# The plane index moved to the innermost dimension of a recurrence's products, bank, coefficients and masked values

## The chip, the cores and the metric

One Trainium2 chip, one NeuronCore. The metric is the device time of one execution in microseconds (us); the median of several runs counts. All data are float32.

## The reference

Four blocks follow one another, each added to its input and layer-normalised: a gated delta-rule attention, a low-rank feed-forward block, a second delta-rule attention (with a short convolution) and a filter in the frequency domain. The input is x of shape (16, 256, 128). The change touches only the first block. It has 16 heads of size 8 and one state S of 8 x 8 for each batch entry and head; over the 256 time steps it runs

```python
def step(S, inp):
    qt, kt, vt, at, gft = inp
    bs1 = jnp.einsum('bhk,bhkv->bhv', kt, S)
    S1 = S + at[..., :, None] * bs1[..., None, :]
    S2 = jnp.exp(gft)[..., None] * S1
    bs2 = jnp.einsum('bhk,bhkv->bhv', kt, S2)
    S3 = S2 + at[..., :, None] * bs2[..., None, :] + kt[..., :, None] * vt[..., None, :]
    o = jnp.einsum('bhk,bhkv->bhv', qt, S3)
    return (S3, o)
```

Only part of the outputs is used afterwards: the last third of a stack in which o stands in every third place, that is o of 86 of the time steps, from step 170 on.

## The kernel before

The 128 partitions hold (head, k), 16 x 8. The state lies as S[h] of 128 x 64 (8 batch entries x 8 values of v) for each of two chains h, which split the 16 batch entries. Two time steps are taken in one: S' is the sum over five planes of a coefficient times something, where four of the planes need a sum over k (done by TensorE with the block matrix sum8) and the fifth is S times a factor. There are 128 double steps, in 8 chunks of 16; with two chains a chunk has 32 half-steps, called slots.

In each half-step, for one chain h:

- VectorE (DVE) multiplies S with coefficients of two planes into T[h] (function times, L635), GpSimd (POOL) does two more planes of T[h] (L487) and the fifth plane of Y[h] (L493). From chunk 5 on POOL also makes the query products qs (L491) between these two.
- TensorE (PE) puts the masked values vm through sum8 into the planes 2 and 3 of the bank (L1173, the V matmul), then all four planes of T[h] on top (L1177, the T matmul). Both matmuls show as two instructions each.
- DVE multiplies the four planes in the bank with B into Y[h] (function outer, L640), and sums the five planes of Y[h] into S[h] (function update, L646).

DVE's order is written out: times of chain 0, outer of chain 1, a coefficient operation, update of chain 1, times of chain 1, outer of chain 0, a coefficient operation, update of chain 0. So each chain's round trip through POOL and PE runs while DVE is at the other chain. Every product, matmul, outer and update waits on semaphores for its inputs.

Between these operations the engines compute the coefficients A, B, X, qp and the masked values vm of the next chunk, one operation at a fixed slot: PE small matmuls in slots 0 to 13, 19, 20, 24 to 27 and (with queries) 29 and 30; DVE in slots 8, 9, 14, 18, 21 to 24 and 27 to 30 (slot 31 with queries); POOL in slots 15, 16, 18, 20, 24 (26, 28 and 31 with queries). ScalarE (ACT) fills vm (L921, eight masked copies a chunk) and copies half of A (L923) and of B (L925); POOL writes the other half of A (slot 18, L453), DVE the other half of B (slot 30, L622). From the middle of chunk 5 on PE also issues one "pick" matmul a half-step, which sums query products into the outputs; its moving operand is read at a step of 8 elements.

After the recurrence come the gate, the output projection and the other blocks, in a software pipeline over pairs of batch entries (from about 500 us to the end). One of their operations is a reduce of 1024 elements to 16 sums (L781), another a triangular inverse, whose step j works on rows of 15 - j elements (L750, L753).

## Time and profile before

| | |
|---|---|
| median of 3 runs | 1062.1 us |
| the runs | 1062.1, 1053.01, 1062.82 us |
| span of the profiled execution | 1050.9 us |
| mean granted TensorE clock | 0.878 of full speed |
| busy: PE, DVE, ACT, POOL | 833.1, 746.4, 314.8, 364.9 us |
| first and last reduce of the recurrence start at | 47.9 and 499.7 us |

The span runs from the first to the last instruction; the profile gives no separate time for that execution, so the fastest of the runs, 1053.01 us, stands 2.1 us above it. Busy time is an average over stages with different limits, and the ends of matmuls are modelled, so for PE the distance between starts says more than the busy time. In the views below, a line of a timeline has the start in us, the duration in us, the engine, the source line, the operation, output and inputs, and in brackets how long the engine had been idle before it and what ended that.

### The profile page before, as it was taken

How to read it: one execution, taken by the hardware profiler on the slowest of the kernel's cores; microseconds unless marked ns; L12 is line 12 of the kernel's file. 1: busy time of each engine (PE TensorE's matmuls, PEld its weight loads, DVE VectorE, ACT ScalarE, POOL GpSimd, SP SyncE). 2: the span in 40 equal slices, each digit the busy share in tenths (PEclk: the TensorE clock that was granted, in tenths of full speed). 3: DMA queues.
4: the chain of work that ended last, by engine and by line, in shares of the span. 5: the costliest groups of instructions: out<-in, count | busy, mean ns of one | idle time of the engine just before them, and what ended most of it. 6: DMA issues, size and time to landing. Idle time of an engine off the chain costs nothing.

```text
span 1050.9 us, 14018 instructions
## 1 busy us (share of the span) xinstructions
PE 833.1 (79%) x4718; PEld 654.3 (62%) x4718; DVE 746.4 (71%) x1931; ACT 314.8 (30%) x462; POOL 364.9 (35%) x723
## 2 busy tenths in 40 slices
PE   2686868786878789899746788889898989879585
PEld 2565656565656677767534556777777676757473
DVE  1499998999999998989333765776766676656442
ACT  1550513324242415000233334334342423312110
POOL 0355554646566876777100211111111111010000
PEclk9788998899989989899867999989998999969575
DMA  5000000000000000000000000000000001000100
GB/s 182 1 1 0 1 2 1 0 0 0 1 1 1 0 1 1 1 1 1 1 1 0 1 11 6 6 6 17 6 16 4 16 1 20 2 19 2 19 11 11
DMA packets 25233, 9.74 MB, mean 9 GB/s; under 512 B 19521, under 2 KB 24722, under 8 KB 24914
## 3 DMA queue, kind: packets, MB, share of 16 engines
q1 hardware_dynamic: 25170, 8.99, 3.5%
q8 instruction: 29, 0.48, 0.2%
q14 instruction: 34, 0.28, 0.1%
HBM read 5.83 MB, written 3.15 MB: 9 GB/s over the span
## 4 chain that ended last, share of the span: by engine, by line
PE 24%; issue 20%; DVE 16%; POOL 5%; ACT 2%; DMA 1%; SPq 1%; POOLq 0%; DVEq 0%
PE bank L1073 18%; PE bank L1177 3%; DVE S L646 2%; DVE work L714 2%; DVE Y L640 1%; POOL rstdF L517 1%; POOL rn L524 1%; DVE work L857 1%; DVE T L635 1%; PE bank L1173 1%; DVE work L753 1%; DVE work L750 1%; POOL T L487 1%; DVE work L691 1%; DVE work L766 1%
## 5 line engine op out<-in xcount | busy, mean ns | idle before, releaser
L1177 PE MATMUL bank<-T,C 128*128 128x256 f32 x512 | 188.7, 454 | 85.5 <-POOL T L487 78.1
L1073 PE MATMUL bank<-work 128*128 128x128 f32 (+4 forms) x1280 | 158.7, 300 | 45.3 <-DVE work L775 12.0
L487 POOL TENSOR_TENSOR T<-S,work 128x128 f32<-128x128 f32 x256 | 128.4, 502 | 170.7 <-DVE S L646 167.7
L646 DVE TENSOR_REDUCE S<-Y 128x64 f32<-128x320 f32 x257 | 180.8, 704 | 5.8
L1073 PEld LDWEIGHTS bank<-work 128*128 128x128 f32 (+2 forms) x1280 | 134.6, 188 | 80.8 <-issue 21.2
L1177 PEld LDWEIGHTS bank<-T,C 128*128 128x128 f32 x512 | 84.2, 207 | 117.3 <-POOL T L487 111.0
L1073 PE MATMUL bank<-work,C 128*128 128x128 f32 (+4 forms) x548 | 134.8, 375 | 14.1 <-DVE work L598 4.5
L640 DVE TENSOR_TENSOR Y<-bank,work 128x256 f32<-128x256 f32 x257 | 107.5, 418 | 15.4 <-PE bank L1177 14.5
L1073 PEld LDWEIGHTS bank<-work,C 128*128 128x128 f32 (+1 forms) x548 | 95.5, 219 | 35.6 <-issue 8.3
L1173 PE MATMUL bank<-work,C 128*128 128x128 f32 x512 | 111.0, 301 | 0.0
L1173 PEld LDWEIGHTS bank<-work,C 128*128 128x128 f32 x512 | 98.7, 212 | 13.2 <-issue 2.9
L635 DVE TENSOR_TENSOR T<-S,work 128x128 f32<-128x128 f32 x256 | 90.6, 354 | 12.0 <-issue 2.7
L517 POOL TENSOR_TENSOR rstdB<-vepsB,halfpow 128x4 f32<-128x4 f32 x16 | 16.1, 1008 | 233.3 <-DVE vepsB L709 233.3
L493 POOL TENSOR_TENSOR Y<-S,work 128x64 f32<-128x64 f32 x256 | 79.5, 311 | 0.0
L517 POOL TENSOR_TENSOR rstdF<-vepsF,halfpow 128x4 f32<-128x4 f32 x16 | 16.9, 1054 | 140.5 <-DVE vepsF L709 140.5
L921 ACT ACTIVATE work<-work,C 128x512 f32<-128x512 f32 x64 | 64.9, 1194 | 0.0
L1073 PE MATMUL bank<-W,work 128*128 128x128 f32 (+1 forms) x256 | 53.3, 324 | 10.1 <-ACT work L988 8.1
L1073 PE MATMUL bank<-C,work 128*128 128x128 f32 (+2 forms) x320 | 57.1, 280 | 1.0 <-ACT work L898 1.0
L524 POOL TENSOR_TENSOR rn<-n2m,halfpow 128x16 f32<-128x16 f32 x8 | 23.2, 2900 | 99.5 <-DVE n2m L783 99.5
L1073 PEld LDWEIGHTS bank<-W,work 128*128 128x128 f32 x256 | 42.9, 209 | 16.9 <-issue 8.4
L1073 PEld LDWEIGHTS bank<-C,work 128*128 128x128 f32 x320 | 50.3, 209 | 2.5 <-ACT work L898 1.3
L703 DVE BATCH_NORM_STATS2 statB<-bank 128x6 f32<-128x128 f32 x64 | 14.2, 285 | 41.0 <-PE bank L1073 41.0
(170 smaller groups left out, 1241.9 us busy)
## 6 DMA issues: line engine op xcount, KB each, us to landing
xtb<-in_xT_dram SPq DMA_DIRECT2D x1, 2048.0 KB
out_dram<-work SPq DMA_DIRECT2D x8, 256.0 KB, 2.3
C<-in_consts_dram SPq DMA_DIRECT2D x1, 1600.0 KB
blocks<-work SPq DMA_DIRECT2D x64, 8.0 KB, 1.5
work<-blocks SPq DMA_DIRECT2D x64, 8.0 KB, 1.7
W<-in_mats_dram SPq DMA_DIRECT2D x1, 832.0 KB
work<-blocks SPq DMA_DIRECT2D x8, 64.0 KB, 2.1
blocks<-work SPq DMA_DIRECT2D x8, 64.0 KB, 2.0
```

Of the source, the lines that this page charges most:

```text
L487: pool.tensor_tensor(T[h][:, 2:4], S[h][:].unsqueeze(1).to_broadcast([P, 2, BH, D0]), A[p][:, dd, 2:4, bs].unsqueeze(3).to_broadcast([P, 2 ...
L493: pool.tensor_tensor(Y[h][:, 4], S[h][:], X[p][:, dd, bs].unsqueeze(2).to_broadcast([P, BH, D0]), ALU.mult).then_inc(y_ready[h], 1)
L517: pool.tensor_tensor(rstd[st][:], veps[st][:], halfpow[:, 0:TILES].unsqueeze(2), ALU.pow).then_inc(ln_pow[st], 1)
L524: pool.tensor_tensor(rn[:], n2m[:], halfpow[:], ALU.pow).then_inc(G["rn_ready"], 1)
L635: v.tensor_tensor(T[h][:, 0:2], S[h][:].unsqueeze(1).to_broadcast([P, 2, BH, D0]), A[p][:, dd, 0:2, BH * h:BH * h + BH].unsqueeze(3).to_br ...
L640: v.tensor_tensor(Y[h][:, 0:4], bank[h][:, 0:4 * BH * D0].rearrange("p (y b v) -> p y b v", y=4, v=D0), B[p][:, dd, :, BH * h:BH * h + BH] ...
L646: v.tensor_reduce(S[h][:], Y[h][:].rearrange("p j b v -> p b v j"), AX.X, ALU.add).then_inc(s_ready[h], 1)
L714: v.tensor_scalar(dst[:, a, :], src[:, a * P:(a + 1) * P], mv[st][:, a, 0:1], rstd[st][:, a, :], ALU.subtract, ALU.mult).then_inc(ln_out[s ...
L921: a.activation(vm[p][:, :, :, r], vc, ACT.Copy, scale=K("rowmask")[:, r:r + 1]).then_inc(vm_act, 1)
L1073: return pe.matmul(o, w, x, start=start, stop=stop)
L1173: nc.tensor.matmul(bank[h][:, 2 * BH * D0:4 * BH * D0], K("sum8"), vm[p][:, 2 * dd:2 * dd + 2, bs, :].rearrange("p t b v -> p t (b v)"), s ...
L1177: nc.tensor.matmul(bank[h][:, 0:4 * BH * D0], K("sum8"), T[h][:].rearrange("p y b v -> p (y b v)"), start=False, stop=True, skip_group_che ...
```

## The change

All tensors of the recurrence that carry a plane index get it as their last dimension: T from (4, 8, 8) to (8, 8, 4) with the plane last, Y from (5, 8, 8) to (8, 8, 5), the bank of PSUM likewise, A and B from (16, 4, 16) to (16, 16, 4), and vm from (32, 16, 8) to (16, 16, 8, 2), the two time steps of a double step last. The number of instructions, their sizes, their order and the semaphores are the same; the access patterns differ:

- update reads 320 neighbours instead of elements 64 apart;
- times and outer on DVE run with the plane innermost (runs of 2 and 4);
- POOL's product keeps its order, plane outermost, and so writes at a step of 4 elements; its fifth plane writes at a step of 5;
- the V matmul reads one run of 128 and writes pairs at a step of 4 elements in the bank; the T matmul writes 256 neighbours as before;
- the writers of A and B (ACT, POOL, DVE) write at a step of 4 elements where they wrote runs of 16;
- ACT's masked copies write at a step of 16 elements, in pairs of passes over time, where they wrote at a step of 8.

```diff
-        A, B, X, qp = ([carve(*shape) for _ in range(2)] for shape in (
-            (DS, 4, NB), (DS, 4, NB), (DS, NB), (CHUNK + 1, NB)))
+            (DS, NB, 4), (DS, NB, 4), (DS, NB), (CHUNK + 1, NB)))
...
-        vm = [carve(CHUNK, NB, D0) for _ in range(2)]
+        vm = [carve(DS, NB, D0, 2) for _ in range(2)]
         S = [sb(f"S{h}", [P, BH, D0]) for h in range(CHAINS)]
-        T = [sb(f"T{h}", [P, 4, BH, D0]) for h in range(CHAINS)]
-        Y = [sb(f"Y{h}", [P, 5, BH, D0]) for h in range(CHAINS)]
+        T = [sb(f"T{h}", [P, BH, D0, 4]) for h in range(CHAINS)]
+        Y = [sb(f"Y{h}", [P, BH, D0, 5]) for h in range(CHAINS)]
...
-                    pool.tensor_tensor(A[p][:, :, 1::2, :].rearrange("p d y b -> p y d b"), nkm[:, 1:3, 1::2, :],
+                    pool.tensor_tensor(A[p][:, :, :, 1::2].rearrange("p d b y -> p y d b"), nkm[:, 1:3, 1::2, :],
...
-                        pool.tensor_tensor(T[h][:, 2:4], S[h][:].unsqueeze(1).to_broadcast([P, 2, BH, D0]),
-                                           A[p][:, dd, 2:4, bs].unsqueeze(3).to_broadcast([P, 2, BH, D0]), ALU.mult).then_inc(t_ready[h], 1)
+                        pool.tensor_tensor(T[h][:, :, :, 2:4].rearrange("p b v y -> p y b v"), S[h][:].unsqueeze(1).to_broadcast([P, 2, BH, D0]),
+                                           A[p][:, dd, bs, 2:4].rearrange("p b y -> p y b").unsqueeze(3).to_broadcast([P, 2, BH, D0]),
+                                           ALU.mult).then_inc(t_ready[h], 1)
...
-                        pool.tensor_tensor(Y[h][:, 4], S[h][:], X[p][:, dd, bs].unsqueeze(2).to_broadcast([P, BH, D0]),
+                        pool.tensor_tensor(Y[h][:, :, :, 4], S[h][:], X[p][:, dd, bs].unsqueeze(2).to_broadcast([P, BH, D0]),
...
-                    v.tensor_tensor(B[p][:, :, 0::2, :].rearrange("p d y b -> p y d b"), e1, e2, ALU.add).then_inc(b_ready, 1)
+                    v.tensor_tensor(B[p][:, :, :, 0::2].rearrange("p d b y -> p y d b"), e1, e2, ALU.add).then_inc(b_ready, 1)
...
-                v.tensor_tensor(T[h][:, 0:2], S[h][:].unsqueeze(1).to_broadcast([P, 2, BH, D0]),
-                                A[p][:, dd, 0:2, BH * h:BH * h + BH].unsqueeze(3).to_broadcast([P, 2, BH, D0]), ALU.mult).then_inc(t_ready[h], 1)
+                v.tensor_tensor(T[h][:, :, :, 0:2], S[h][:].unsqueeze(3).to_broadcast([P, BH, D0, 2]),
+                                A[p][:, dd, BH * h:BH * h + BH, 0:2].unsqueeze(2).to_broadcast([P, BH, D0, 2]), ALU.mult).then_inc(t_ready[h], 1)
...
-                v.tensor_tensor(Y[h][:, 0:4], bank[h][:, 0:4 * BH * D0].rearrange("p (y b v) -> p y b v", y=4, v=D0),
-                                B[p][:, dd, :, BH * h:BH * h + BH].unsqueeze(3).to_broadcast([P, 4, BH, D0]),
+                v.tensor_tensor(Y[h][:, :, :, 0:4], bank[h][:, 0:4 * BH * D0].rearrange("p (b v y) -> p b v y", y=4, v=D0),
+                                B[p][:, dd, BH * h:BH * h + BH, :].unsqueeze(2).to_broadcast([P, BH, D0, 4]),
...
-                v.tensor_reduce(S[h][:], Y[h][:].rearrange("p j b v -> p b v j"), AX.X, ALU.add).then_inc(s_ready[h], 1)
+                v.tensor_reduce(S[h][:], Y[h][:], AX.X, ALU.add).then_inc(s_ready[h], 1)
...
-                    a.activation(vm[p][:, :, :, r], vc, ACT.Copy, scale=K("rowmask")[:, r:r + 1]).then_inc(vm_act, 1)
+                    a.activation(vm[p][:, :, :, r, :].rearrange("p d b t -> p d t b"), vc.rearrange("p (d t) b -> p d t b", t=2), ACT.Copy, scale=K("rowmask")[:, r:r + 1]).then_inc(vm_act, 1)
...
-                        nc.tensor.matmul(bank[h][:, 2 * BH * D0:4 * BH * D0], K("sum8"),
-                                         vm[p][:, 2 * dd:2 * dd + 2, bs, :].rearrange("p t b v -> p t (b v)"),
+                        nc.tensor.matmul(bank[h][:, 0:4 * BH * D0].rearrange("p (n y) -> p n y", y=4)[:, :, 2:4], K("sum8"),
+                                         vm[p][:, dd, bs, :, :].rearrange("p b v t -> p (b v) t"),
...
-                        nc.tensor.matmul(bank[h][:, 0:4 * BH * D0], K("sum8"), T[h][:].rearrange("p y b v -> p (y b v)"),
+                        nc.tensor.matmul(bank[h][:, 0:4 * BH * D0], K("sum8"), T[h][:].rearrange("p b v y -> p (b v y)"),
```

ACT's copies into A and B change in the same way as the writes of POOL and DVE.

## Rows read from the trace of the kernel before

**Rows 1.** Stretches, one chunk each: busy us (count) by engine, clock, DMA.
```profile
160.30:215.80 55.50, 43.43 (x213) 34.06 (x213) 51.87 (x110) 17.81 (x22) 30.08 (x69) 0.87 0.00 0
...
385.90:450.40 64.50, 57.18 (x292) 48.63 (x292) 56.20 (x110) 18.88 (x28) 47.10 (x106) 0.90 0.00 1
450.40:499.70 49.30, 48.13 (x202) 34.83 (x202) 43.18 (x96) 4.12 (x10) 35.62 (x96) 0.97 0.00 1
```

**Rows 2.** Source line 646, the reduce: ns min/median/max, first and last start.
```profile
L646 DVE TENSOR_REDUCE S<-Y x257: 606/705/747, 47.9 to 499.7; 128x64 f32<-128x320 f32 x129
```

**Rows 3.** Timeline of one plain half-step in chunk 2.
```profile
168.12 0.70 DVE L646 TENSOR_REDUCE S<-Y 128x64 f32<-128x320 f32 x1
...
168.86 0.29 DVE L635 TENSOR_TENSOR T<-S,work 128x128 f32<-128x128 f32 x1
168.91 0.51 POOL L487 TENSOR_TENSOR T<-S,work 128x128 f32<-128x128 f32 x1 [0.63 <-DVE S L646]
169.07 0.42 DVE L640 TENSOR_TENSOR Y<-bank,work 128x256 f32<-128x256 f32 x1
...
169.47 0.70 PE L1177 MATMUL bank<-T,C 128*128 128x256 f32 x2 [0.48 <-POOL T L487]
169.52 0.70 DVE L646 TENSOR_REDUCE S<-Y 128x64 f32<-128x320 f32 x1
```

**Rows 4.** Groups of instructions on POOL up to 500 us: busy us, mean ns, idle.
```profile
L493 POOL TENSOR_TENSOR Y<-S,work 128x64 f32<-128x64 f32 x256 | 79.5, 311 | 0.0
L491 POOL TENSOR_TENSOR work<-S,work 128x128 f32<-128x128 f32 x96 | 38.5, 401 | 0.0
```

**Rows 5.** Timeline, a half-step with a coefficient operation on POOL.
```profile
184.17 1.28 POOL L446 TENSOR_TENSOR work<-work 128x512 f32<-128x512 f32 x1
...
184.83 0.77 DVE L635 TENSOR_TENSOR T<-S,work 128x128 f32<-128x128 f32 x1
```

**Rows 6.** Timeline, T matmuls of two successive half-steps, slots 12 and 13.
```profile
178.85 0.60 PE L1177 MATMUL bank<-T,C 128*128 128x256 f32 x2
...
180.34 0.60 PE L1177 MATMUL bank<-T,C 128*128 128x256 f32 x2
```

**Rows 7.** Timeline, T matmuls of chunk 6; pick, V, T and POOL's product of chunk 7.
```profile
391.88 0.60 PE L1177 MATMUL bank<-T,C 128*128 128x256 f32 x2
...
393.45 0.60 PE L1177 MATMUL bank<-T,C 128*128 128x256 f32 x2
...
468.36 0.62 PE L1073 MATMUL bank<-work,C 128*128 128x128 f32 x2
...
468.80 0.40 PE L1173 MATMUL bank<-work,C 128*128 128x128 f32 x2
...
469.04 0.60 PE L1177 MATMUL bank<-T,C 128*128 128x256 f32 x2
...
471.21 0.51 POOL L487 TENSOR_TENSOR T<-S,work 128x128 f32<-128x128 f32 x1 [0.28 <-DVE S L646]
```

**Rows 8.** Groups on DVE by form: reduce of neighbours, rows 15 and 14, pairs, column.
```profile
L781 DVE TENSOR_REDUCE n<-work 128x16 f32<-128x1024 f32 x8 | 9.6, 1205 | 8.6 <-ACT work L1031 8.6
...
L753 DVE TENSOR_TENSOR work<-work 64x64 f32<-64x64 f32 x1 | 0.2, 218 | 0.0
...
L753 DVE TENSOR_TENSOR work<-work 64x28 f32<-64x28 f32 x1 | 0.2, 179 | 0.0
...
L753 DVE TENSOR_TENSOR work<-work 64x15 f32<-64x15 f32 x1 | 0.2, 167 | 0.0
...
L753 DVE TENSOR_TENSOR work<-work 64x28 f32<-64x28 f32 x1 | 0.2, 180 | 0.0
L753 DVE TENSOR_TENSOR work<-work 64x15 f32<-64x15 f32 x1 | 0.2, 177 | 0.0
```

**Rows 9.** Groups on ACT: the masked copy, and a copy of the same size.
```profile
L921 ACT ACTIVATE work<-work,C 128x512 f32<-128x512 f32 x64 | 64.9, 1194 | 0.0
...
L914 ACT ACTIVATE work<-work 128x512 f32<-128x512 f32 x8 | 5.0, 630 | 0.3
```

More of the change, by code:

```diff
@@ L155, in carve @@
             assert taken[0] <= WORK
-            names = "abcd"[:len(shape)]
+            names = "abcde"[:len(shape)]
             return v if len(shape) == 1 else v.rearrange(
@@ L195, in layers_kernel @@
         assert CHUNK >= GATE_T
-        vm = [carve(CHUNK, NB, D0) for _ in range(2)]
+        vm = [carve(DS, NB, D0, 2) for _ in range(2)]
         S = [sb(f"S{h}", [P, BH, D0]) for h in range(CHAINS)]
-        T = [sb(f"T{h}", [P, 4, BH, D0]) for h in range(CHAINS)]
-        Y = [sb(f"Y{h}", [P, 5, BH, D0]) for h in range(CHAINS)]
+        T = [sb(f"T{h}", [P, BH, D0, 4]) for h in range(CHAINS)]
+        Y = [sb(f"Y{h}", [P, BH, D0, 5]) for h in range(CHAINS)]
         f1s = sb("f1s", [D0, CN])
-        yn = vm[1].rearrange("p t b v -> p (t b v)").rearrange("p (b t) -> p b t", t=NT)
+        yn = vm[1].rearrange("p d b v t -> p (d b v t)").rearrange("p (b t) -> p b t", t=NT)
         assert CHUNK * NB * D0 == NB * NT
@@ L920, in coefficients @@
                         o_take(2)
-                    a.activation(vm[p][:, :, :, r], vc, ACT.Copy, scale=K("rowmask")[:, r:r + 1]).then_inc(vm_act, 1)
+                    a.activation(vm[p][:, :, :, r, :].rearrange("p d b t -> p d t b"), vc.rearrange("p (d t) b -> p d t b", t=2), ACT.Copy, scale=K("rowmask")[:, r:r + 1]).then_inc(vm_act, 1)
                 a.wait_ge(m_ready, s + 1)
-                a.activation(A[p][:, :, 0::2, :].rearrange("p d y b -> p y d b"), nkm[:, 1:3, 0::2, :], ACT.Copy).then_inc(ab_act, 1)
+                a.activation(A[p][:, :, :, 0::2].rearrange("p d b y -> p y d b"), nkm[:, 1:3, 0::2, :], ACT.Copy).then_inc(ab_act, 1)
                 a.wait_ge(n_ready, s + 1)
-                a.activation(B[p][:, :, 1::2, :].rearrange("p d y b -> p y d b"), nkm[:, 0:2, 1::2, :], ACT.Copy).then_inc(ab_act, 1)
+                a.activation(B[p][:, :, :, 1::2].rearrange("p d b y -> p y d b"), nkm[:, 0:2, 1::2, :], ACT.Copy).then_inc(ab_act, 1)
                 o_take(3)
```

## The prediction, made before the change was built

> **What bounds the kernel now.** I first cut the span into stages. The recurrence runs in eight chunks of 32 half-steps; a half-step is one product/outer/sum round of one of the two chains. Its reduces start at 47.9 us and the last of the 257 at 499.7 us [rows 2], so it is 452 of the 1050.9 us. Nothing before or after it is touched, except that the first chunk's coefficients are written in the new order. The stage view of single chunks shows VectorE (DVE) busy 51.9 of 55.5 us in chunk 2, while TensorE (PE) and GpSimd (POOL) have air; in chunk 6 PE is busy 57.2 of 64.5 us, and in chunk 7 48.1 of 49.3 [rows 1]. So the early chunks are DVE's, and the late ones are contested.
>
> Next I read the timeline of one plain half-step [rows 3]. From reduce start to the next product is 0.74 us, product to outer 0.21, outer to the next reduce 0.45: 1.40 us, with DVE never idle. The other limit is the loop of one chain, which has two half-steps to come round: reduce end to POOL's product 0.09, that product 0.51, 0.05 to the matmul, 0.70 for it, some 0.05 to the outer (the gap between POOL's end and PE's start is that long), 0.45, reduce 0.70: 2.55 us, or 1.27 a half-step. The chain's slack is thus only 0.13 us a half-step.
>
> I then sorted the 256 distances between successive reduce starts (first and last start in [rows 2]):
> - 98 are plain, 1.30 to 1.45 us: 63 in chunks 0 to 4, 10 in chunk 5, 1 in chunk 6, 24 in chunk 7.
> - 34 in chunks 0 to 4 (1.88 to 2.01 us) hold one of DVE's own 512-element coefficient operations; 12 in chunks 5 and 6 (near 2.12) do so beside a fuller POOL queue.
> - about 28, four a chunk in seven chunks, are POOL's: one of its coefficient operations of 1.28 us stands between two products, and DVE's product, which reads two SBUF operands, takes 0.77 us beside it [rows 5].
> - In the rest PE issues back to back: around slots 11 to 13 its T matmuls start 1.49 us apart [rows 6], and in chunk 6, with two coefficient matmuls and one pick a half-step, 1.57 [rows 7].
>
> **What the change does, part by part.**
>
> The reduce. It reads 320 elements, each 256 bytes from the one before, in 705 ns [rows 2]. The only other reduce reads 1024 neighbours in 1205 ns [rows 8]. At VectorE's pace of about 1.04 ns an element (the 49 elements between the 15- and the 64-element forms cost that; the forms with 28 stand between), the latter has 138 ns of fixed cost, so 320 neighbours would take 138 + 333 = 471 ns. The excess of 234 ns is 0.73 ns an element read. The small triangular operations show the same price directly: 15 elements in one row take 167 ns, the same 15 down a column 177 ns, 10 ns for 14 steps or 0.7 ns each; 28 elements as rows of 14 take 179, as pairs 180 [rows 8]. So the excess is what single-element strides cost, pairs already cost nothing, and the reduce falls by 0.23 us. Other bound: 0, if the 64 short sums and not the stride are what costs; 1205 ns leaves little room for that, but it has 16 sums only.
>
> Outer and product on DVE. Their innermost runs become 4 and 2; by the pair rows 0 extra. Upper bound by the column price, 0.09 us on the product. I take 0.
>
> The V matmul. It reads one run of 128 instead of two of 64 and writes pairs at a step of 16 bytes into the bank. No row shows a stepped PSUM write. Bounds: 0, and a doubling, which the pick shows for a moving operand read at a step of 32 bytes: 0.44 us from its start to the next against 0.24 for V [rows 7]. I take 0, since the pairs on DVE are nearest in form. The Trainium skill, PSUM — Partial Sum Buffer, section Specifications (TRN2), says that any non-contiguous pattern slows matmuls significantly; here that would be the doubling, a rival below. No row before the change shows it.
>
> POOL. Its product now writes each element 16 bytes from the last, its fifth plane 20 bytes. No POOL row has such a write. Bounds: 0, and ScalarE's (ACT's) masked copies, which write at 32 bytes: 1194 ns against 630 for the same size written in a run, 1.10 ns an element [rows 9], so 0.14 us on the product and 0.07 on the fifth plane. POOL already spends (401 - 311)/64 = 1.4 ns an element on plain runs [rows 4]; the strided reduce's whole pace is (705 - 138)/320 = 1.77 ns. If the stride only sets a floor to the pace, POOL loses the difference, 0.37 ns, or 0.05 us on 128 elements. I take 0.04 on the product, 0.02 on the plane, 0.16 on the 512-element coefficient write. The Trainium skill, GPSIMD Engine Reference, Performance pitfalls for Q7 kernels, prices reads at a step above 8 bytes at 2.9 cycles instead of 1.9; were it so for writes, my estimate from the page is 0.11 us on the product (128 cycles at its 1.2 GHz), and the total below would be near 1047.
>
> DVE's own coefficient write (slot 30) becomes a column write of 512: 0.7 x 512 = 0.35 us, seven times on the path. ACT's two coefficient copies go from 630 toward 1194 ns, and its masked copies step 64 bytes instead of 32. ACT is busy 17.8 of 55.5 us in chunk 2 [rows 1] and nothing needs these before the next chunk, so 0; were that cover gone, 1.1 us a chunk.
>
> No wait is added or moved; semaphores and issue order stay. What is late next: DVE's half-step becomes 1.17, the chain's loop (2.55 - 0.23 + 0.04)/2 = 1.18, PE with coefficients or with a pick 1.57 - 0.44 = 1.13, POOL with its query product, which idles 0.28 of a half-step in chunk 7 [rows 7], 1.41 - 0.28 + 0.06 = 1.19. All four limits lie within 0.06 us of each other, so no more than 0.22 can be had, and in chunk 7 some 0.2.
>
> **The sum.** Gains: 98 plain half-steps x 0.22 = 21.6, less 0.5 for POOL in chunk 7; 34 x 0.23 = 7.9; 12 x 0.12 = 1.4 (half, PE being close); ten half-steps a little above 1.45 with small DVE work 1.2. None in POOL's 28 or in PE's. Together 31.6 us. Costs: POOL's 28 x 0.06 = 1.7, its coefficient write 7 x 0.16 = 1.1, DVE's 2.4, the first chunk's serial coefficients 0.8: 6.0. Net 25.6, say 26 us. The profiled execution goes from a span of 1050.9 to about 1025. The runs shown lie 2.1 to 11.9 us above that span; from their median, 1062.1 - 26 = 1036 us. With POOL's cost at 0 it is some 30 us (1032); a run from the faster end of the spread before, 1053, would come to 1024.
>
> **Rivals.**
> - The reduce does not speed up: its price is by sum, not stride. For it: no reduce with short contiguous sums is in the trace. Against it: the column rows give 0.7 ns where the reduce needs 0.73. Then only the costs remain: 1068 us.
> - V doubles. PE then needs 1.13 + 0.22 = 1.35 where it has coefficients or picks (some 25 plain half-steps of chunks 0 to 4 keep 0.07 of the 0.22, chunk 7 keeps 0.06), and 0.22 more in about 28 PE-bound half-steps of chunks 0 to 4 (6 us) and in 24 of chunks 5 and 6 (5 us). Gains shrink to about 10 + 1 + 1.5 + 8.5 = 21, costs grow to 17: 1058 us. Against it: the pairs.
> - POOL's single-element writes are dear, and it ends slower. With an extra p on the product (p/2 on the plane, 4p on the coefficient write): at p = 0.3 us the chain allows 1.31, so 63 plain half-steps gain 6; POOL with the query product needs 1.13 + 0.45 = 1.58, so 34 of them lose 6; DVE's coefficient half-steps gain 8; POOL's 28 lose 12.6, its coefficient write 8.4, DVE's 2.4, the start 2: 17 slower, 1079 us. The balance turns at about p = 0.21, 1.6 ns an element. For it: POOL sits in the chain [rows 3] and no row bounds it. Against it: the largest single-stride price in the trace is 1.10 ns.
>
> **How the numbers follow.** Chances: forecast 0.62, no faster reduce 0.10, V doubled 0.12, dear POOL 0.16. A measurement of this kernel can tell about 1% from no change, so faster means below 1051. Nearly all of the forecast and a little of the V case are faster, 0.63; the reduce case, most of the V case and the milder third of the POOL case are within 1%, 0.23; the rest of POOL is slower, 0.14. The range reaches from 1024, the forecast without POOL cost from a fast run, to 1068, the reduce case; outside are the dear POOL writes and a small tail below.
>
> **What would show it.** The reduce near 470 ns at 320 elements; the outer still near 418 and POOL's product near 0.51 to 0.56 us; V's start-to-start distance near 0.24; plain half-steps of 1.17 to 1.20 in chunks 0 to 4 with chunk 6 hardly shorter. POOL's product above 0.7, or T matmuls more than 1.7 us apart in chunk 6, would make the prediction wrong, as would a reduce that stays near 700.

## The result, and the profile after

The changed kernel takes 1022.89 us (median of 4 runs, 1022.06 to 1023.71). The kernel before, with a fourth run on the same chip, takes 1058.13 us (1053.01 to 1062.82). The ratio is 0.9665 with a 95% interval of 0.9631 to 0.9699: 35 us faster. The forecast was 1036 us, with a range down to 1024. The sign came as forecast, and so did the fall of the reduce; the gain is larger by a third, and the time lies 1.1 us below the range. The step that failed is the gain put down for the half-steps with DVE's own coefficient operations: a wait in them went over to POOL.

The span of the profiled execution is 1020.3 us, against 1050.9. Line numbers after 486 are one higher than before. The reduce, in the view of one source line, answers to [rows 2]:

```profile
L647 DVE TENSOR_REDUCE S<-Y x257: 427/486/489, 47.0 to 467.2; 128x64 f32<-128x320 f32 x129
```

The median went from 705 to 486 ns, and the recurrence, first to last reduce, from 451.8 to 420.2 us: 31.6 us less. What comes before it is 0.9 us shorter, what comes after it 1.9 us longer. The stage view of chunks 2, 6 and 7 answers to [rows 1]:

```profile
152.05:203.15 51.10, 39.90 (x213) 32.22 (x212) 45.48 (x109) 18.52 (x22) 34.08 (x69) 0.93 0.00 0
...
362.60:421.30 58.70, 52.75 (x292) 45.20 (x292) 48.30 (x110) 20.27 (x29) 48.67 (x106) 0.97 0.00 1
421.30:467.20 45.90, 44.36 (x202) 34.12 (x202) 36.64 (x95) 4.11 (x9) 37.14 (x97) 1.00 0.00 1
```

The reader is to see the third column of busy times, DVE's: 45.5 of 51.1 us in chunk 2, where it was 51.9 of 55.5. DVE now has air there, while PE in chunk 7 still has next to none. A plain half-step in chunk 2, as a timeline, answers to [rows 3]:

```profile
156.69 0.49 DVE L647 TENSOR_REDUCE S<-Y 128x64 f32<-128x320 f32 x1
...
157.21 0.29 DVE L636 TENSOR_TENSOR T<-S,work 128x128 f32<-128x128 f32 x1
...
157.26 0.54 POOL L487 TENSOR_TENSOR T<-S,work 128x128 f32<-128x128 f32 x1 [0.38 <-DVE S L647]
157.42 0.42 DVE L641 TENSOR_TENSOR Y<-bank,work 128x256 f32<-128x256 f32 x1
...
157.88 0.49 DVE L647 TENSOR_REDUCE S<-Y 128x64 f32<-128x320 f32 x1
```

From reduce to reduce it takes 1.19 us, 0.21 less; product (0.29) and outer (0.42) are unchanged, and POOL's product takes 0.54 where it took 0.51.

The groups of instructions on DVE and POOL in the recurrence show what else moved (x is the count, then busy us and mean ns of one). The first fence is the kernel before, the second the changed one:

```profile
L640 DVE TENSOR_TENSOR Y<-bank,work 128x256 f32<-128x256 f32 x257 | 107.5, 418 | 15.4 <-PE bank L1177 14.5
...
L604 DVE TENSOR_TENSOR work<-work 128x512 f32<-128x512 f32 x8 | 6.6, 827 | 0.0
L622 DVE TENSOR_TENSOR work<-work 128x512 f32<-128x512 f32 x8 | 6.6, 827 | 0.0
...
L459 POOL TENSOR_TENSOR work<-work 128x512 f32<-128x512 f32 x8 | 13.0, 1626 | 1.8 <-DVE work L604 1.8
L453 POOL TENSOR_TENSOR work<-work 128x512 f32<-128x512 f32 x7 | 9.9, 1409 | 0.0
```

```profile
L641 DVE TENSOR_TENSOR Y<-bank,work 128x256 f32<-128x256 f32 x257 | 107.7, 419 | 35.0 <-PE bank L1178 34.0
...
L623 DVE TENSOR_TENSOR work<-work 128x512 f32<-128x512 f32 x8 | 8.7, 1082 | 0.0
...
L605 DVE TENSOR_TENSOR work<-work 128x512 f32<-128x512 f32 x7 | 4.8, 681 | 0.0
...
L494 POOL TENSOR_TENSOR Y<-S,work 128x64 f32<-128x64 f32 x256 | 95.4, 373 | 0.0
...
L459 POOL TENSOR_TENSOR work<-work 128x512 f32<-128x512 f32 x8 | 11.0, 1369 | 1.8 <-DVE work L605 1.8
L453 POOL TENSOR_TENSOR work<-work 128x512 f32<-128x512 f32 x7 | 9.9, 1409 | 0.0
```

Three things are to be seen. DVE's coefficient operation of slot 22 (L604, now L605) takes 681 ns instead of 827, though the change touches none of its operands; those of slots 23, 24 and 29 fell in the same way. One of the eight behind the 827 lies ahead of the recurrence. In it, each of the 28 operations of these four slots took 0.81 to 0.82 us before in chunks 0 to 4 and 0.92 to 0.93 in chunks 5 and 6, and each takes 0.68 after. POOL's fifth plane (L494) takes 373 ns on average instead of 311 [rows 4], and POOL's coefficient operation f2y (L459) 1369 instead of 1626, though nothing of it changed either. And DVE now waits 34.0 us for PE ahead of the outer; before it was 14.5.

I number half-steps by the slot of the code whose reduce ends them (an expectation below may name the one in which it starts). The sums of half-steps over all 32 slots show where the 31.6 us lie, beside what the prediction's terms give for the same chunks (its 0.8 us for the first chunk's serial coefficients, which come before the first reduce, are put to chunks 0 to 4):

| chunks | before, us | after, us | difference | by the prediction's terms |
|---|---|---|---|---|
| 0 to 4 | 278.8 | 260.3 | -18.5 | -18.4 |
| 5 | 59.2 | 55.3 | -3.9 | -2.2 |
| 6 | 64.6 | 58.7 | -5.9 | -0.2 |
| 7 | 49.3 | 45.9 | -3.4 | -4.8 |

The repeat of the changed kernel below has 47.3 us in chunk 7, where the half-step of slot 3 alone takes 3.50 us instead of 2.12, so the last row is good to 1.4 us at best.

### The profile page after: what moved, and what is told of

It is laid out like the page before. It is cut to its first block, busy times and chain, and to the rows that moved or that the text cites. A ratio compares the mean times of both kernels' runs of the same rounds, so it can differ in the third digit from the quotient of the medians.

```text
span 1020.3 us, 14018 instructions
## 1 busy us (share of the span) xinstructions
PE 812.6 (80%) x4718; PEld 645.5 (63%) x4718; DVE 694.3 (68%) x1931; ACT 320.0 (31%) x462; POOL 388.3 (38%) x723
## 4 chain that ended last, share of the span: by engine, by line
PE 25%; issue 21%; DVE 13%; POOL 7%; ACT 2%; DMA 1%; SPq 1%; POOLq 0%; DVEq 0%
PE bank L1074 19%; PE bank L1178 3%; DVE work L715 2%; POOL rstdF L518 1%; PE bank L1174 1%; POOL rn L525 1%; DVE work L858 1%; POOL T L487 1%; DVE work L754 1%; DVE work L751 1%; DVE work L692 1%; DVE S L647 1%; DVE work L767 1%; POOL work L492 1%; POOL rstdB L518 1%
## 5 line engine op out<-in xcount | busy, mean ns | idle before, releaser
L1178 PE MATMUL bank<-T,C 128*128 128x256 f32 x512 | 180.8, 437 | 74.2 <-POOL T L487 68.2
L487 POOL TENSOR_TENSOR T<-S,work 128x128 f32<-128x128 f32 x256 | 134.6, 526 | 116.5 <-DVE S L647 111.8
L647 DVE TENSOR_REDUCE S<-Y 128x64 f32<-128x320 f32 x257 | 123.8, 482 | 5.8
L1074 PEld LDWEIGHTS bank<-work,C 128*128 128x128 f32 (+1 forms) x548 | 91.5, 208 | 34.5 <-issue 9.1
L636 DVE TENSOR_TENSOR T<-S,work 128x128 f32<-128x128 f32 x256 | 100.8, 394 | 12.2 <-issue 2.8
L494 POOL TENSOR_TENSOR Y<-S,work 128x64 f32<-128x64 f32 x256 | 95.4, 373 | 0.0
L922 ACT ACTIVATE work<-work,C 128x512 f32<-128x512 f32 x64 | 62.0, 1138 | 0.0
L492 POOL TENSOR_TENSOR work<-S,work 128x128 f32<-128x128 f32 x96 | 44.8, 466 | 0.0
```

The lines of the kernel that those rows point to most:

```text
L487: pool.tensor_tensor(T[h][:, :, :, 2:4].rearrange("p b v y -> p y b v"), S[h][:].unsqueeze(1).to_broadcast([P, 2, BH, D0]), A[p][:, dd, bs ...
L492: pool.tensor_tensor(qs[:, blk % 2, t:t + 2, bs, :], S[h][:].unsqueeze(1).to_broadcast([P, 2, BH, D0]), qp[p][:, 2 * dd:2 * dd + 2, bs].un ...
L494: pool.tensor_tensor(Y[h][:, :, :, 4], S[h][:], X[p][:, dd, bs].unsqueeze(2).to_broadcast([P, BH, D0]), ALU.mult).then_inc(y_ready[h], 1)
L636: v.tensor_tensor(T[h][:, :, :, 0:2], S[h][:].unsqueeze(3).to_broadcast([P, BH, D0, 2]), A[p][:, dd, BH * h:BH * h + BH, 0:2].unsqueeze(2) ...
L647: v.tensor_reduce(S[h][:], Y[h][:], AX.X, ALU.add).then_inc(s_ready[h], 1)
L922: a.activation(vm[p][:, :, :, r, :].rearrange("p d b t -> p d t b"), vc.rearrange("p (d t) b -> p d t b", t=2), ACT.Copy, scale=K("rowmask ...
```

## The experiments

The theory after the comparison had three parts. (1) The reduce paid for its stride, not for its 64 short sums. (2) DVE's coefficient operations became faster because of a turn: where POOL and DVE each have an operation with two SBUF operands, the one that starts first runs and the other waits, and a shift of 0.03 us in POOL's product changed who is first. (3) The base, a median of three runs, was too high. The rival to (2) was PE: at a higher granted clock its half-steps are shorter, whoever waits on DVE. Each ratio is to the runs of the kernel before in the same batch on the same chip.

**The sum's order alone.** Only Y is turned; T, bank, A, B and vm stay, so the outer and POOL's fifth plane write single elements.

```diff
-        Y = [sb(f"Y{h}", [P, 5, BH, D0]) for h in range(CHAINS)]
+        Y = [sb(f"Y{h}", [P, BH, D0, 5]) for h in range(CHAINS)]
...
-                v.tensor_tensor(Y[h][:, 0:4], bank[h][:, 0:4 * BH * D0].rearrange("p (y b v) -> p y b v", y=4, v=D0),
+                v.tensor_tensor(Y[h][:, :, :, 0:4].rearrange("p b v y -> p y b v"), bank[h][:, 0:4 * BH * D0].rearrange("p (y b v) -> p y b v", y=4, v=D0),
...
-                v.tensor_reduce(S[h][:], Y[h][:].rearrange("p j b v -> p b v j"), AX.X, ALU.add).then_inc(s_ready[h], 1)
+                v.tensor_reduce(S[h][:], Y[h][:], AX.X, ALU.add).then_inc(s_ready[h], 1)
```

> The kernel before with only the five-plane buffer Y turned; products, bank, coefficients and masked values keep the old order, so the outer writes single elements 20 bytes apart. Theory (single-element strides cost 0.7 ns an element on VectorE, wherever they are): reduce 705 to about 482 ns, outer 418 to about 600 ns (256 x 0.7 more), plain half-step 1.40 to about 1.36, and the kernel 2 to 12 us faster than before. Rival (the short sums and not the stride cost the reduce, and something else in the change made it fast): reduce stays near 700. Second rival (strided writes are free on VectorE when they stay near): outer near 420 and the kernel some 30 us faster, so that the turning of the other tensors was not needed.

Measured: 1039.26 us, ratio 0.9845 (0.982 to 0.987). The groups of DVE and one line of POOL:

```profile
L640 DVE TENSOR_TENSOR Y<-bank,work 128x256 f32<-128x256 f32 x257 | 157.7, 614 | 16.7 <-PE bank L1177 15.9
L646 DVE TENSOR_REDUCE S<-Y 128x64 f32<-128x320 f32 x257 | 123.6, 481 | 5.9
...
L487 POOL TENSOR_TENSOR T<-S,work 128x128 f32<-128x128 f32 x256 | 128.0, 500 | 149.9 <-DVE S L646 147.2 <-PE bank L1073 1.4 <-ACT work L925 0.6
```

The reduce is at 481 ns with no other tensor turned, so (1) holds: the stride cost 223 ns, 0.70 ns an element. The outer now pays for writing single elements what the reduce saves, 614 - 418 = 196 ns, 0.77 ns an element. A plain half-step stays near 1.37 us. The 18 us that this kernel still gains lie in half-steps with other work: in those of slots 22, 23, 24, 29 and 30 alone, over chunks 0 to 6, 7.6 us (71.3 to 63.7). The longer outer makes DVE's operation come later there: in slot 22 of chunk 2 it starts 0.13 us after POOL's plane and takes 0.70 us, so it hardly waits. Turning the other tensors as well is worth the other half.

**The kernel before, once more.** No edit; for the base and for how much executions differ.

> The kernel before, unchanged. My sum was made against an execution with a span of 1050.9 us and then carried to the median of runs that fall near 1053 and near 1062. Theory A (two levels that belong to the kernel's own timing, for instance who wins a port or a buffer first): single runs again lie near 1053 or near 1062 and few between, and a profile of a slow one has whole groups of half-steps or one stage longer at about the same granted clock. Theory B (the clock alone): the slower runs have a mean granted clock lower by 0.005 or more. Theory C (drift between chips or hours): all runs of this call lie together.

Measured: 1056.78 us (10 runs, 1054.51 to 1066.16), ratio 0.9995 (0.9966 to 1.0025). The other 49 runs of the kernel before have medians of 1057.69, 1058.11, 1056.44 and 1059.86 by batch, so the median of three runs, 1062.1, was a high draw. The profiled execution shown ahead of the prediction was a low one: two of these 59 runs are below 1053.01 us. The ten runs neither fall into two levels nor follow the mean granted clock (1066.16 us at 0.879, 1054.57 at 0.874). The profile of this repeat has a span of 1056.0 us, 5.1 above it, and a recurrence of 456.9 us, also 5.1 longer. Of that, 4.8 us lie in slots 1 to 3 and 18 to 21 of chunks 0 to 4 (23.9 to 26.4 and 38.0 to 40.3 us). The half-step of slot 21, for one, takes 2.98 and 2.89 us in two of these chunks, at a granted clock of 0.59 and 0.68; in the execution shown first it took 1.88 to 1.89 in all five, at 1.00.

**The turn, made and undone.** Two kernels. In the first, the kernel before is given a POOL product that runs over pairs, and so ends about 0.04 us later; its output is in the old order. In the second, the changed kernel gets a one-element memset ahead of DVE's operations in slots 22, 23, 24, 29 and 30, so that POOL's fifth plane (in chunks 5 and 6 its query product) starts first again.

```diff
-                        pool.tensor_tensor(T[h][:, 2:4], S[h][:].unsqueeze(1).to_broadcast([P, 2, BH, D0]),
-                                           A[p][:, dd, 2:4, bs].unsqueeze(3).to_broadcast([P, 2, BH, D0]), ALU.mult).then_inc(t_ready[h], 1)
+                        pool.tensor_tensor(T[h][:, 2:4].rearrange("p y b v -> p b v y"), S[h][:].unsqueeze(3).to_broadcast([P, BH, D0, 2]),
+                                           A[p][:, dd, 2:4, bs].rearrange("p y b -> p b y").unsqueeze(2).to_broadcast([P, BH, D0, 2]), ALU.mult).then_inc(t_ready[h], 1)
```

> The kernel before with one line changed: POOL's product runs over pairs of planes innermost, so that it writes and reads strided and should be slower than 0.51 us; no tensor moves and the reduce stays at 0.705 us. Theory of the turn (in the kernel before, POOL's fifth-plane product takes the shared port some 0.04 us ahead of VectorE's 512-element coefficient operation, which then waits; when POOL's product ends a little later, VectorE goes first): those operations fall from 846 to about 690 ns, half-steps 21 to 23 of a chunk from 2.00 to about 1.88, and the kernel is 3 to 8 us faster although POOL got slower, if the product grows by 0.03 to 0.1 us. Rival (they fell in the changed kernel because of its layouts): they stay near 846, and the kernel is as before or slower by up to 10 us.

```diff
+                if slot in (22, 23, 24, 29, 30):
+                    v.memset(n2m[:, slot - 22:slot - 21], 0.0)
```

> The changed kernel with a one-element memset on VectorE (about 62 ns) ahead of its coefficient operations of slots 22, 23, 24, 29 and 30, 35 in all. Theory of the turn: VectorE comes 0.06 us later than POOL's fifth-plane product, POOL goes first again, the operations go from 681 back to 800 ns or more, and the kernel is 5 to 10 us slower (35 x (0.06 + 0.12) = 6). Rival (no turn at the port): only the memsets' own 35 x 0.06 = 2 us.

The timelines of slot 22 in chunk 2 show the turn. First the kernel before, then the changed one, then the changed one with DVE held back:

```profile
196.61 0.51 POOL L487 TENSOR_TENSOR T<-S,work 128x128 f32<-128x128 f32 x1 [1.09 <-DVE S L646]
...
197.08 0.29 POOL L493 TENSOR_TENSOR Y<-S,work 128x64 f32<-128x64 f32 x1
197.11 0.81 DVE L604 TENSOR_TENSOR work<-work 128x512 f32<-128x512 f32 x1
```

```profile
186.28 0.54 POOL L487 TENSOR_TENSOR T<-S,work 128x128 f32<-128x128 f32 x1 [2.05 <-DVE S L647]
...
186.77 0.85 POOL L494 TENSOR_TENSOR Y<-S,work 128x64 f32<-128x64 f32 x1
186.78 0.68 DVE L605 TENSOR_TENSOR work<-work 128x512 f32<-128x512 f32 x1
```

```profile
188.06 0.30 POOL L494 TENSOR_TENSOR Y<-S,work 128x64 f32<-128x64 f32 x1
188.07 0.83 DVE L607 TENSOR_TENSOR work<-work 128x512 f32<-128x512 f32 x1
188.10 0.06 DVE L588 MEMSET n2m<- 128x1 f32 x1
```

The two starts are stamped at most 0.03 us apart and don't tell the order; the durations do. Where POOL's plane takes 0.29, DVE's operation takes 0.81, so DVE has waited 0.13; where DVE's takes 0.68, POOL's plane takes 0.85 and has waited 0.55. The second is the larger wait, but it is on the engine that the half-step doesn't wait for. With DVE held back the rows are again as before the change. The memset is over at 188.16 and POOL's plane at 188.36, so it is POOL that DVE's operation waits for there, not the memset. In chunks 5 and 6 the partner is POOL's query product; the same slot in chunk 6, before and after:

```profile
428.93 0.40 POOL L491 TENSOR_TENSOR work<-S,work 128x128 f32<-128x128 f32 x1
428.95 0.93 DVE L604 TENSOR_TENSOR work<-work 128x512 f32<-128x512 f32 x1
```

```profile
402.55 0.95 POOL L492 TENSOR_TENSOR work<-S,work 128x128 f32<-128x128 f32 x1
402.56 0.68 DVE L605 TENSOR_TENSOR work<-work 128x512 f32<-128x512 f32 x1
```

The Trainium skill, SBUF — State Buffer, section Who interferes with whom, says that a VectorE instruction with two SBUF inputs contends with a GpSimd instruction that reads SBUF, and that issue order and not the shape of the operation decides who blocks. These rows agree: the same two operations, 0.81 and 0.29 one way, 0.68 and 0.85 the other.

Undone in the changed kernel: 1032.46 us, ratio 0.9752 (0.972 to 0.9785), against 1022.89 of the changed kernel and 1025.28 of its repeat below, so 7 to 10 us lost. Over chunks 0 to 6 the half-steps of slots 22, 23, 24, 29 and 30 sum to 66.9 us where the changed kernel has 60.3 and the kernel before 71.3: 6.6 us of the loss stand there. That is a sum over 35 half-steps; the neighbours in slots 25 to 28 and 31 give 1.9 us of it back. The rest of the longer recurrence (428.9 us) lies mostly at the starts of chunks 5 and 6 (3.5 us) and in chunk 7 (1.4); half-steps at these places differ between executions of one kernel too, so it is not put down to the turn.

Made in the kernel before: 1057.4 us, ratio 1.0004 (0.9982 to 1.0027), so no gain where 3 to 8 us were expected. The turn did come: DVE's operation of slot 22 takes 681 ns there, and the half-steps of the five slots sum to 65.6 instead of 71.3 us, with reduce, outer and tensors as they were. But slots 18 to 21 of chunks 0 to 4 lengthened from 38.0 to 42.7 us, slots 25 to 28 and 31 of chunks 0 to 6 from 64.2 to 66.9, and slots 8 to 17 of chunks 0 to 4 from 84.8 to 86.4. So the kernel with the turn and a longer POOL product is no faster in sum. Of the 4.7 us in slots 18 to 21, 3.5 are in slot 21, which takes 2.86 to 3.13 us in three of the five chunks, at a granted clock of 0.57 to 0.69; the repeat of the kernel before has two such half-steps and the execution shown first none. How much of the rest is the longer product is open.

**The clock, held up in both kernels.** Two or three spare matmuls of 128 columns into an unused PSUM bank in slots 14 to 18, 21 to 23 and 28 to 31 of chunks 0 to 4; beside them the changed kernel again, unedited.

```diff
+                            if not outs:
+                                for _ in range({14: 2, 15: 3, 16: 3, 17: 3, 18: 2, 21: 2, 22: 2, 23: 2, 28: 2, 29: 2, 30: 2, 31: 2}.get(slot, 0)):
+                                    mm(bank[7][:, 0:P], K("sum8"), K("ident"))
```

> The changed kernel once more, as the measure for the others of this call and for its spread. Theory (the spread of the kernel before comes from stretches in which TensorE's clock is granted at half, and the changed kernel has fewer of them in the recurrence): its runs stay within 4 us of each other near 1023, those of the kernel before spread over 8 us or more. Rival (the spread is the chip's): both spread alike.

> The changed kernel with two or three spare 128-column matmuls (into a bank that nobody reads then) in the slots of chunks 0 to 4 where TensorE has no coefficient work. Theory (half-clock stretches follow TensorE's idle gaps and lengthen the chain's loop): the mean granted clock of chunks 0 to 4 rises from 0.92 to 0.97 or more, the half-steps of near 3 us at slot 21 and of 2.1 us at a chunk's start disappear, and the kernel is 4 to 12 us faster. Rival (clock is off the path, or the spare matmuls stand in its way): same within 3 us, or up to 15 us slower.

> The kernel before with the same spare matmuls. Theory (the clock's part of the gain is separate from the reduce): the granted clock of chunks 0 to 4 rises from 0.90 to 0.97 or more, the spread of the runs shrinks below 5 us, and the kernel is 4 to 12 us faster than before; its plain half-steps stay at 1.40 us. Rival: same within 3 us or slower.

Why this is to be tried is seen in the changed kernel's stages around slot 21 of chunk 2 (columns as in [rows 1]; the clock is the third number from the end):

```profile
174.00:180.00 6.00, 3.64 (x16) 2.67 (x16) 5.80 (x11) 6.00 (x7) 5.62 (x10) 1.00 0.00 0
180.00:182.70 2.70, 1.24 (x6) 1.19 (x7) 2.59 (x6) 0.39 (x1) 2.32 (x5) 0.89 0.00 0
182.70:185.70 3.00, 3.00 (x14) 2.80 (x13) 1.96 (x4) 0.00 (x0) 1.53 (x4) 0.53 0.00 0
185.70:190.00 4.30, 2.37 (x12) 1.67 (x10) 4.20 (x12) 2.41 (x2) 3.11 (x5) 1.00 0.00 0
```

PE had been busy for some half of the stretches before; then it is busy without a break for 3.00 us at a granted clock of 0.53, so close to 1.2 of its 2.4 GHz, with DVE idle for a third of the time. That half-step takes 3.05 us. With the spare matmuls it takes 1.87, and the clock there is 1.00:

```profile
177.00:179.60 2.60, 1.65 (x13) 1.41 (x12) 2.56 (x5) 1.58 (x2) 2.60 (x5) 1.00 0.00 0
179.60:181.50 1.90, 1.88 (x12) 1.78 (x13) 1.76 (x6) 0.00 (x0) 1.52 (x4) 1.00 0.00 0
```

Measured: the repeat of the changed kernel 1025.28 us, ratio 0.9663 (0.9601 to 0.9726); with spare matmuls 1016.95 us, 0.9598 (0.9533 to 0.9662); the kernel before with them 1050.85 us, 0.9931 (0.9902 to 0.996). The mean clock from 47 to 300 us went from 0.92 to 0.98 in the changed kernel, and from 0.90 to 0.97 in the one before. Three things follow. The clock is not the gain of the change: with it held up in both, the medians still differ by 33.9 us and the recurrences by 35.1 (447.4 and 412.3). Nor is it the gain in the slots of the turn: slots 22, 23, 24, 29 and 30 sum to 60.3 us in the changed kernel with and without the spare matmuls, and to 71.6 and 71.3 in the kernel before. And a kernel that keeps DVE from waiting by giving PE useless work is 8 us faster still. Not all came as expected: of the half-steps of 2.1 us at a chunk's start those of chunks 0 and 2 stayed, the runs of the kernel before still spread over 7.7 us, and those of the changed kernel's repeat over 5.2.

**POOL's write of A out of slot 18.** In the chunks without queries it is done in two halves in slots 27 and 28.

```diff
-                if slot == 18:
+                if slot == 18 and q:
...
+                if slot in (27, 28) and not q:
+                    pool.wait_ge(m_ready, s + 1)
+                    x = pool.tensor_tensor(A[p][:, :, :, 1 + 2 * (slot - 27)], nkm[:, slot - 26, 1::2, :],
+                                           even(fch), ALU.mult)
+                    if slot == 28:
+                        x.then_inc(ax_ready, 1)
```

> The changed kernel with POOL's coefficient write of A (512 elements, slot 18) cut into two halves at slots 27 and 28, where VectorE's own operation reads PSUM; chunks with queries keep the old place. Theory (POOL's long operations hold a half-step because VectorE's product must wait for the shared port): the half-steps at slots 18 and 19 shrink from 1.66 + 1.99 to about 1.66 + 1.20, those at 27 and 28 stay near 1.65, and the kernel is 3 to 6 us faster. Rival (slots 27 and 28 then become POOL's): the half-steps there grow to 2 us and nothing is won.

Measured: 1020.93 us, ratio 0.9633 (0.9569 to 0.9696), 4 us below the repeat of the changed kernel in the same batch; the two intervals overlap. Slot 19 in chunk 2, the changed kernel and then this one:

```profile
179.69 1.28 POOL L453 TENSOR_TENSOR work<-work 128x512 f32<-128x512 f32 x1
180.01 1.11 DVE L636 TENSOR_TENSOR T<-S,work 128x128 f32<-128x128 f32 x1
```

```profile
178.87 0.29 DVE L642 TENSOR_TENSOR T<-S,work 128x128 f32<-128x128 f32 x1
```

Here DVE's product is the one that comes second and waits, 1.11 us instead of 0.29. The half-step goes from 1.99 to 1.18 us, while slots 27 and 28 stay as long as in the repeat; their DVE operation, which reads one operand from PSUM, takes 0.68 us beside POOL's half of the write (0.73). By the profiles chunks 0 to 4 are 6.5 us shorter than in the repeat, and chunks 5 and 6, where nothing was edited, 3.3 longer. About half of the 6.5 us is slot 19. Most of the other half is slot 21: near 3 us in three of the five chunks in both executions of the changed kernel, at a granted clock of 0.50 to 0.67, and 1.86 or 1.87 in four of five here. Whether the move did that is not shown.

**Both together.** First with spare matmuls in chunks 5 and 6 too, then without.

```diff
-                            if not outs:
-                                for _ in range({14: 2, 15: 3, 16: 3, 17: 3, 18: 2, 21: 2, 22: 2, 23: 2, 28: 2, 29: 2, 30: 2, 31: 2}.get(slot, 0)):
-                                    mm(bank[7][:, 0:P], K("sum8"), K("ident"))
+                            spare = {21: 2, 22: 2, 23: 2, 28: 1, 31: 1} if outs else {14: 2, 15: 3, 16: 3, 17: 3, 18: 2, 21: 2, 22: 2, 23: 2, 28: 2, 29: 2, 30: 2, 31: 2}
+                            for _ in range(spare.get(slot, 0)):
+                                mm(bank[7][:, 0:P], K("sum8"), K("ident"))
```

> The changed kernel with the two edits joined: POOL's write of A moved out of slot 18 into two halves at slots 27 and 28 of the chunks without output, and spare 128-column matmuls into an unused PSUM bank in slots 14 to 18, 21 to 23 and 28 to 31 of chunks 0 to 4, in chunks 5 and 6 at slots 21 to 23, 28 and 31. The changed kernel is near 1025 us in its repeat; the spare matmuls alone gave 1017, the moved write alone 1021. If the two gains are separate (one is time in which PE's matmuls run at a lower granted clock, the other a half-step in which DVE waits for POOL), they add: 1025 - 8 - 4, so 1010 to 1015 us, with slot 19 near 1.2 us and slot 21 near 1.87 in the same profile. If the half-step that the move shortens was long because of the clock, the second edit adds nothing: 1016 to 1018.

> The changed kernel with POOL's write of A moved to slots 27 and 28 and spare matmuls in chunks 0 to 4 alone, as in the kernel that had 1016.95 us. Of the kernel that had spare matmuls in chunks 5 and 6 too, the recurrence is 409.9 us against 412.3 with the spare matmuls alone: chunks 0 to 4 together 3.1 us shorter, chunks 5 and 6 together 2.2 us longer. If the late chunks' spare matmuls are what ate the gain, a median of 1012 to 1015 and chunks 5 and 6 back at 53.9 and 58.8 us, chunks 0 to 4 at 249. If what one edit gives the other takes, 1016 to 1018.

Measured: 1017.79 us, ratio 0.9606 (0.9558 to 0.9654), for the first; 1014.9 us (6 runs), 0.9591 (0.9548 to 0.9634), for the second. The first missed its 1010 to 1015. In the second, chunks 5 and 6 are back at 53.8 and 58.8 us (54.6 and 60.3 with spare matmuls in them), and chunks 0 to 4 sum to 249.1 us against 252.3 with the spare matmuls alone. So the two gains do add in the half-steps, about 3 us, and the first kernel lost 2.3 us in chunks 5 and 6, most of it in slots 20 and 21. That its spare matmuls did this is not shown: the kernel with the moved write and no spare matmuls had 56.8 and 60.5 us there. By whole times the second is not told apart from the spare matmuls alone (0.9591 and 0.9598). It has the lowest median of this study.

**V's write as single elements.** The changed kernel with the masked values in the old order, so that V reads two runs and writes each plane as single elements 16 bytes apart in PSUM.

```diff
-        vm = [carve(DS, NB, D0, 2) for _ in range(2)]
+        vm = [carve(CHUNK, NB, D0) for _ in range(2)]
...
-                        nc.tensor.matmul(bank[h][:, 0:4 * BH * D0].rearrange("p (n y) -> p n y", y=4)[:, :, 2:4], K("sum8"),
-                                         vm[p][:, dd, bs, :, :].rearrange("p b v t -> p (b v) t"),
+                        nc.tensor.matmul(bank[h][:, 0:4 * BH * D0].rearrange("p (n y) -> p y n", y=4)[:, 2:4, :], K("sum8"),
+                                         vm[p][:, 2 * dd:2 * dd + 2, bs, :].rearrange("p t b v -> p t (b v)"),
```

> The changed kernel with ScalarE's masked values back in the old order (plane outermost), so that the V matmul's moving operand is contiguous, and the matmul writes each plane's values as single elements 16 bytes apart in PSUM in place of pairs. If a write of single elements apart slows the matmul, V goes from 0.24 to as much as 0.44 us from its start to the next matmul's start, the price that the pick's moving operand at a step has in the same trace; V is on the path of every half-step of the recurrence's later phase, so the kernel is 10 to 17 us slower than the changed kernel. If PSUM takes single elements as it takes pairs, V stays within 0.02 us of 0.24 and the kernel within 3 us of the changed kernel.

Measured: 1025.47 us, ratio 0.9689 (0.9646 to 0.9732), so no price that can be told from the spread of the changed kernel (1022.89 and 1025.28). Pick, V and T matmuls of chunk 7, this kernel and then the changed one, answer to [rows 7]:

```profile
446.00 0.62 PE L1074 MATMUL bank<-work,C 128*128 128x128 f32 x2
...
446.44 0.40 PE L1174 MATMUL bank<-work,C 128*128 128x128 f32 x2
...
446.68 0.60 PE L1178 MATMUL bank<-T,C 128*128 128x256 f32 x2
```

```profile
438.15 0.62 PE L1074 MATMUL bank<-work,C 128*128 128x128 f32 x2
...
438.59 0.40 PE L1174 MATMUL bank<-work,C 128*128 128x128 f32 x2
...
438.83 0.60 PE L1178 MATMUL bank<-T,C 128*128 128x256 f32 x2
```

V to T is 0.24 us in each, as it was before the change [rows 7], with a write of neighbours, of pairs or of single elements. The Trainium skill's sentence on PSUM from the prediction (PSUM — Partial Sum Buffer, Specifications (TRN2)) does not come true here for this write: fp32, 128 columns, a step of 16 bytes. The pick, whose moving operand is read at a step, still takes 0.44.

## Why the prediction was off

**The base.** The forecast went from the median of three runs, 1062.1 us. With a fourth run it is 1058.13, and the 59 further runs have medians of 1056 to 1060. That is 4.0 of the 13.1 us between 1036 and 1022.89.

**The execution that was costed.** Between the two profiled executions the span fell by 30.6 us, between the medians the time fell by 35.2. The other 4.6 us are, but for 0.3, that the profiled execution of before was a low draw (its time 1053.01, 5.1 below the median) while that of the changed kernel (1022.06) stands 0.8 below its own. The repeat of the kernel before shows where a usual execution has those 5 us: in half-steps in which PE is last, at chunk starts and in slots 18 to 21. The prediction saw the spread of 2.1 to 11.9 us and put it into the range, but counted no gain in it.

**The term that was mis-sized: "34 x 0.23 = 7.9; 12 x 0.12 = 1.4 (half, PE being close)", less DVE's 2.4.** For the 35 half-steps of slots 22, 23, 24, 29 and 30 in chunks 0 to 6 these terms give 25 x 0.23 + 10 x 0.12 - 2.4 = 4.6 us. They measured 71.3 to 60.3, so 11.0: 6.4 us more, and the recurrence as a whole came out 6.0 us above the 25.6 of the sum. The missing piece is the turn: each of these operations had been waiting for POOL since before the change, and a POOL product that ends 0.03 us later let DVE go first. Undoing the turn put back 6.6 us in these same half-steps, which leaves 4.4, what the terms gave. "No wait is added or moved" was true of the semaphores, but this wait, which no semaphore shows, moved from DVE to POOL. (34 x 0.23 is 7.8, not 7.9; that changes nothing.) The prediction had the sign of it in hand: it used a DVE product of 0.77 us beside a POOL operation [rows 5], and did not ask, for DVE's own operations, which engine comes first and by how much.

**"Chunk 6 hardly shorter"** failed with it: 64.6 to 58.7 us, where the terms gave 0.2. Its T matmuls in slots 4 to 7 are 1.56 to 1.57 us apart as before, as forecast, so the half-steps in which PE is last gave nothing; 1.9 us are the five half-steps with the turn, and 1.2 the one of slot 21, which was 3.45 in that execution, at a granted clock of 0.63, against 2.20 at 1.00 in chunk 5, and 2.22 at 1.00 after. The other 2.8 us are single half-steps that went both ways (the largest: slot 2 by 0.9 down, slot 25 by 0.8 down and slot 26 by 0.8 up); what moved them is not shown.

**"None in POOL's 28 or in PE's"** held only in sum, not one by one. In chunks 0 to 4 the half-step of slot 13 went from 1.68 to 1.92, where DVE arrives earlier and its outer then waits 0.65 us for PE; that of slot 25 went from 1.74 to 2.00, where DVE's product waits out POOL's coefficient operation f2y (L459), which the turn starts earlier; that of slot 26 went from 1.67 to 1.18. In chunk 7 the 3.4 us are less than the 4.8 of the terms because some half-steps grew: those of slots 7 and 15, in which PE has an output matmul ahead of the pick, went from 2.10 and 2.09 to 2.34 and 2.35 us, and three that were plain went from 1.41 to between 1.58 and 1.67.

**What held.** The reduce: 482 ns on average against the 470 forecast, a fall of 0.22. Outer (419 ns) and product (0.29) without a price for runs of 4 and 2. POOL's product 0.54, 0.03 longer, where 0.04 was taken; its fifth plane 0.30 to 0.31 where it doesn't wait, 0.02 longer. V 0.24. The plain half-step 1.18 to 1.19 within 1.17 to 1.20. DVE's column write of B: 1082 against 681 ns for the same shape undisturbed, 0.40 where 0.35 was taken. ACT's copies into A and B went from 0.64 and 0.63 to about 1.15 us, hidden as said. POOL's write of A cost nothing: 1409 ns before and after, where 0.16 us was taken. The 0.11 us on the product that the prediction estimated from the Trainium skill, GPSIMD Engine Reference, section Performance pitfalls for Q7 kernels, is not borne out by that 0.03. The rivals fell: the reduce's price was the stride, V did not double, and POOL's stride costs 0.03 us on the product.

## What to carry to other kernels

Price an access pattern by the element, from the smallest operations of the trace that differ in the pattern alone: that gave the reduce to 3%. Then list, for each half-step, the pairs of VectorE and GpSimd operations with two SBUF operands that start close together, here 0.01 to 0.03 us apart; a change that shifts either one can hand the wait from one engine to the other, and what that is worth is the wait of the engine on the path, here 6.6 us of 35, of which neighbouring half-steps took back 1.9. And take the base from as many runs as there are, and ask where among them the profiled execution lies before a gain is read from it.

## What was not expected of the hardware

- A single-element stride in fp32 costs VectorE 0.70 ns an element read (the reduce, 704 to 481 ns on 320) and 0.77 ns an element written (the outer, 418 to 614 ns on 256); runs of 2 and 4 cost nothing.
- GpSimd pays 0.03 us for a product of 128 elements written 16 bytes apart, with its coefficients read 16 bytes apart too (0.51 to 0.54), and nothing that shows on its 512-element write of A (1409 ns in both).
- PSUM takes single elements 16 bytes apart from a matmul at the pace of neighbours (0.24 us from V to T).
- Spare matmuls raise the mean granted clock of the first 250 us of the recurrence from 0.92 to 0.98 and shorten the kernel by 8 us.
